# Order of the row loads, of the first constants' loads, and of the work around the first scores in a two-layer attention and experts kernel

**Trace summary.** How to read it: one execution, slowest core, us unless ns; L and a number is a source line. 1 busy time by engine, 2 the same in 40 slices (tenths; PEclk the granted TensorE clock), 3 DMA queues, 4 the chain that set the end, 5 groups by cost and what they waited for, 6 DMA issues and landing times.

```text
span 1754.8 us, 49765 instructions
## 1 busy us (share of the span) xinstructions
PE 1647.1 (94%) x19349; PEld 1185.7 (68%) x19353; DVE 982.6 (56%) x2079; ACT 988.9 (56%) x2043; POOL 827.7 (47%) x906
## 2 busy tenths in 40 slices
PE   7899999999999999999999899888888999999996
PEld 5544455555547998988787566555556999996664
DVE  6688898777772222222999676444443222226785
ACT  5666666766664444444555466555455444445773
POOL 7233588777773544543122102555553555552322
PEclk9999999999999999999999999999999999999999
DMA  9900003000015777774342100111112323223433
GB/s 337 395 2 2 14 28 96 29 24 29 29 38 161 228 222 223 222 225 128 106 135 77 52 3 14 38 37 36 36 35 57 85 83 98 85 64 89 118 103 92
DMA packets 172423, 170.05 MB, mean 97 GB/s; under 512 B 20800, under 2 KB 139584, under 8 KB 169248
## 3 DMA queue, kind: packets, MB, share of 16 engines
q1 hardware_dynamic: 151440, 128.76, 24.4%
q0 software_dynamic: 16832, 34.64, 5.7%
q10 hardware_dynamic: 3920, 3.46, 0.7%
HBM read 97.16 MB, written 69.63 MB: 95 GB/s over the span
## 4 chain that ended last, share of the span: by engine, by line
PE 76%; issue 6%; DVE 5%; POOL 3%; ACT 3%; another core or an unknown queue 3%; DMA 2%; SPq 2%; ACTq 0%; DVEq 0%; POOLq 0%
PE ps L1797 12%; PE ps L1788 12%; PE ps L1591 10%; PE ps L1615 4%; PE ps L1747 4%; PE ps L1555 4%; PE ps L1719 3%; PE ps L1682 3%; PE ps L1836 3%; PE ps L1824 3%; PE ps L1751 3%; PE ps L1556 2%; PE ps L1728 2%; ACT s_PX L852 2%
## 5 line engine op out<-in xcount | busy, mean ns | idle before, releaser
L595 POOL DMA_INDIRECT xd<-s_XN,s_slots x256 | 250.9, 980 | 138.3 <-issue 73.8
L786 ACT ACTIVATE s_S<-ps 128x512 f32<-128x512 f32 x384 | 210.0, 595 | 153.0 <-PE ps L1591 142.7
L1452 DVE TENSOR_TENSOR s_PP<-ps,s_S 128x1024 f32<-128x1024 f32 x192 | 234.6, 1222 | 91.6 <-PE ps L1591 57.4
L852 ACT ACTIVATE s_PX<-ps,s_scl 128x1024 f32<-128x1024 f32 x128 | 135.6, 1110 | 204.1 <-PE ps L1728 204.1
L1591 PE MATMUL ps<-s_QM,s_KK 32*128 32x512 f32 x1536 | 244.4, 644 | 5.1 <-ACT s_S L786 4.8
L1302 DVE TENSOR_REDUCE s_RS<-ps 128x8 f32<-128x1024 f32 x128 | 150.8, 1219 | 158.2 <-remote 84.3
L612 POOL DMA_INDIRECT yd<-s_Y,s_to x142 | 135.9, 957 | 147.9 <-DVE s_to L1389 108.6
L867 ACT ACTIVATE s_HH<-ps,s_LG 128x256 f32<-128x256 f32 x284 | 123.8, 473 | 145.1 <-PE ps L1788 144.9
L628 POOL TENSOR_SCALAR_AFFINE_SELECT s_S<-s_S 128x1024 f32<-128x1024 f32 x128 | 140.5, 1098 | 125.9 <-ACT s_S L786 118.2
L612 POOL DMA_INDIRECT yd<-s_XN,s_to x128 | 122.5, 957 | 132.0 <-DVE s_to L1389 104.8
L867 ACT ACTIVATE s_XN<-ps,s_b1s 128x256 f32<-128x256 f32 x256 | 113.0, 473 | 126.4 <-PE ps L1788 122.3
(11 more groups left out here) (220 smaller groups left out, 3021.9 us busy)
## 6 DMA issues: line engine op xcount, KB each, us to landing
s_W<-in_up_w SPq DMA_DIRECT2D x71, 256.0 KB
s_W<-in_down_w SPq DMA_DIRECT2D x71, 256.0 KB
s_X<-xd SPq DMA_DIRECT2D x135, 132.0 KB
xd<-s_zero SPq DMA_DIRECT2D x16, 1056.0 KB, 18.1
s_YG<-yd SPq DMA_DIRECT2D x32, 256.0 KB, 3.7
s_XN<-yd SPq DMA_DIRECT2D x32, 256.0 KB, 4.0
yd<-s_zero SPq DMA_DIRECT2D x7, 1056.0 KB, 27.5
s_DBt<-in_down_b SPq DMA_DIRECT2D x71, 64.0 KB
```

Of the source, the lines that this page charges most:

```text
L595: e.indirect_dma_start(out=xd, out_offset=bass.IndirectOffsetOnAxis(ap=m.slots[:, k, i:i + 1], axis=0), in_=m.XNp[:, i, 0:C + 1], in_offse ...
L786: e.mul(m.S1[u % 3][:, t * 512:(t + 1) * 512], m.PA[:, t * 512:(t + 1) * 512], 1.0 / 64.0).then_inc(s.ev1, 1)
L852: e.activation(m.PX[hp][:, 2 * half:2 * half + 2, :].rearrange("p r n -> p (r n)"), m.ps[:, (2 + 2 * half) * 512:(4 + 2 * half) * 512], AC ...
L1452: e.tensor_tensor(m.PP[u % 4][:], m.PB[u % 2], m.S1[u % 3][:], ALU.mult).then_inc(s.prod, 1)
```

**Old kernel.**

- time, median of 3: 1744.53 us (1744.06 to 1747.9)
- profiled execution, its own time: 1756.03 us
- its span: 1754.8 us
- TensorE busy: 1647.1 us, 94% of the span
- VectorE busy: 982.6 us, 56%
- ScalarE busy: 988.9 us, 56%
- GpSimd busy: 827.7 us, 47%
- DMA moved: 170.05 MB, mean 97 GB/s; 337 and 395 GB/s in the first two of 40 slices
- chain that ended last: TensorE 76%, issue 6%, VectorE 5%, GpSimd 3%, ScalarE 3%, DMA 2%

**Reference program.**

```python
x = L0_attn_x                                     # (32, 256, 128)
xn = _layernorm(x)
s = _L0_attn_ref(xn, Wq1, Wk1, Wq2, Wk2, Wv, Wout)
g = _silu(_L0_ffn_ref(xn, gate_w, bias, up_w, up_b, down_w, down_b, sw_up, ...))
x = x + s * g
xn = _layernorm(x)
s = _L1_attn_ref(xn, q_w, k_w, v_w, o_w, o_b, unity_scale)
g = _silu(_L1_ffn_ref(xn, wg, w1, b1, w2, b2))
x = x + s * g

# first attention: 16 heads of 8 channels, no softmax
s1 = einsum('bqhd,bkhd->bhqk', rotary(q1), rotary(k1))
s2 = einsum('bqhd,bkhd->bhqk', rotary(q2), rotary(k2))
pattern = where(causal, s1 / D * (s2 / D), 0.0)
y = einsum('bhqk,bkhd->bqhd', pattern, v) @ Wout.T

# first experts: top 2 of 8, with gelu, and a shared expert
scores = sigmoid(xf @ gate_w + bias)
top_scores, top_idx = top_k(scores, 2)            # normalised to sum 1
up = einsum('th,ehi->tei', xf, up_w) + up_b
eo = einsum('tei,eih->teh', gelu(up), down_w) + down_b
out = shared * 0.1 + einsum('teh,te->th', eo * 0.1, w)
out = out / (max(abs(out)) + 1e-06)
```

**Patch.** In `expert_rows` the load of block i + 5's rows is issued ahead of the weights of block i + 4, where before the rows of block i + 4 were issued behind the weights of block i + 4. In `sync_program` the loads of `W0` and `cs` go behind the second of eight input chunks. VectorE makes the four masked copies of the first batch's first queries in the new `first_masks`; ScalarE makes those of its second queries earlier. ScalarE's copy of the first values, two routing constants' loads, the load of `upb` and a cast of the identity move behind the first scores' copy.

```diff
--- before.py
+++ after.py
@@ -454,11 +454,12 @@
         load(i)
     if n == 0:
         first_stage_loads(e, m, s)
+    load(4)
     for i in range(x.n):
+        if i + 5 < x.n:
+            load(i + 5)
         if n == 0 and 1 <= i < x.n - 4:
             expert_weights(e, m, s, i + 4)
-        if i + 4 < x.n:
-            load(i + 4)
     for k in range(4):
         e.wait_ge(Y[k], 32 * len(range(k, x.n, 4)))
 
@@ -537,8 +538,9 @@
     e.dma_start(m.VG[:, 0:P], a["w0"][:, 8 * P:9 * P]).then_inc(s.wv0, 16)
     for k in range(8):
         e.dma_start(m.XN[:, 8 * k:8 * k + 8, :], m.xv[:, 8 * k:8 * k + 8, :]).then_inc(s.x[k], 16)
-    e.dma_start(m.W0, a["w0"][:, 0:8 * P].rearrange("c (m n) -> c m n", m=8)).then_inc(s.w0, 16)
-    e.dma_start(m.cs[:], a["c_cs"]).then_inc(s.w0, 16)
+        if k == 1:
+            e.dma_start(m.W0, a["w0"][:, 0:8 * P].rearrange("c (m n) -> c m n", m=8)).then_inc(s.w0, 16)
+            e.dma_start(m.cs[:], a["c_cs"]).then_inc(s.w0, 16)
     e.wait_ge(s.zero_ready, 1)
     for k in range(8):
         e.wait_ge(s.x[k], 16)
@@ -917,7 +919,8 @@
             ins.then_inc(s.norm_a, 1)
         if k == 9:
             e.wait_ge(s.const, 96)
-            query_masks(e, m, s, 0, 0, range(4))
+            e.wait_ge(s.qm, 1)
+            query_masks(e, m, s, 0, 1, range(4))
         if k >= 2:
             g = 2 * (k - 2)
             e.wait_ge(s.vl, g + 1)
@@ -925,11 +928,6 @@
             e.copy(values_kept(m, g), values_banks(m, g)[:, :, :, 0:P]).then_inc(s.va, 1)
         if 2 <= k < 9:
             turned_copies(e, m, s, k - 1)
-    query_masks(e, m, s, 0, 1, range(4))
-    value_copy(e, m, s, 0)
-    e.copy(m.identb[:], m.ident[:])
-    e.dma_start(m.upb[:], a["up_b"].rearrange("e (p j) -> p e j", j=4)).then_inc(s.upb, 16)
-    route_consts(e, m, s, m.r0)
     for u in range(-1, NU + 4):
         v, b = u % 6, u // 6
         if v == 2 and u >= 0:
@@ -940,12 +938,17 @@
         if u < 0:
             e.wait_ge(s.gate, 1)
             e.activation(m.SC[:], m.SC[:], ACT.Exp, scale=-1.0).then_inc(s.gate_exp, 1)
+            value_copy(e, m, s, 0)
+            e.dma_start(m.upb[:], a["up_b"].rearrange("e (p j) -> p e j", j=4)).then_inc(s.upb, 16)
+            route_consts(e, m, s, m.r0)
             continue
         if b + 1 < NB:
             if v in (0, 1):
                 query_masks(e, m, s, b + 1, 0, (2 * v, 2 * v + 1))
             if v in (3, 4):
                 query_masks(e, m, s, b + 1, 1, (2 * v - 6, 2 * v - 5))
+        if u == 2:
+            e.copy(m.identb[:], m.ident[:])
         if v == 2 and b >= 1:
             e.wait_ge(s.pv, 3 * b)
             e.copy(m.RS[:, (b - 1) * 256:b * 256], m.PS[6][:, 0:256]).then_inc(s.yt, 1)
@@ -1246,6 +1249,15 @@
         e.tensor_tensor(m.KK[b % 2][:, x // 2, :], rt[:, 0:256], rt[:, 256:512], ALU.add).then_inc(s.ka, 1)
 
 
+def first_masks(e, m, s):
+
+    e.wait_ge(s.rq, 1)
+    e.wait_ge(s.const, 96)
+    for j in range(4):
+        i = e.tensor_scalar(m.QM[0][:, 0, j, :], m.RQ[0][:], m.mk[j], None, ALU.mult)
+    i.then_inc(s.qm, 1)
+
+
 def end_dve(e, m, s, o, g, k):
 
     U, YG, X, am = m.U[g % 2], m.YG[g % 3], m.XB[g % 5], m.am[g % 2]
@@ -1434,6 +1446,7 @@
         if k >= 3:
             rotate(e, m, s, (k - 3) // 4, (k - 3) % 4)
     logits_kept(e, m, s, 6)
+    first_masks(e, m, s)
     logits_kept(e, m, s, 7)
     rotate(e, m, s, 1, 1)
     gate = gate_first(e, m, s, o)
```

**Forecast.** TensorE was taken to bound the kernel nearly everywhere; gains of 7.5 (experts' rows), 2.7 (layer norm) and 2 us (first scores) made 12 us off 1744.5, so 1732.5 us, between 1726 and 1740.

**Outcome.** The edit hardly moved the run time (-0.38%).

The changed kernel took 1738.46 us (median of 5 runs, 1736.68 to 1739.61) beside 1744.53 us of the kernel before: a ratio of 0.9962, 95% interval 0.9949 to 0.9974. It is faster by 6.1 us, where 12 us were forecast; 1738.46 us lies inside the forecast's range of 1726 to 1740.

What follows compares the result with a forecast made beforehand.

Steps and rivals of the forecast that it cites:

- The experts' term: First experts' blocks: issuing each block's rows earlier, ahead of the weights, recovers 7.5 us of 8.2 us lost.
- strongest way to a slower kernel: Late weights hold each experts' block 0.1 us; delayed inputs and issues cost 2 us over their gain: 1753 us; slower 0.03.
- One step within it: First experts: each block's rows are issued one block (3.73 us) earlier, ahead of the weights.
- The layer norm's term: Layer norm: earlier constants end a 4.0 us TensorE wait, delayed inputs cost 1.3 us: 2.7 us gained.
- the first scores' term: First attention scores: ScalarE's copy directly follows the logits, ending TensorE's 2.2 us idle; 2 us counted despite DMA issues before the second copy.

**Why the forecast's direction was right and its size was not.**

**The main cause.** The kernel is faster because the first experts' rows now land before TensorE wants them. With the reordering of the row loads alone (each issued before the weights that were ahead of it) the kernel took 1736.75 us beside 1744.25, 7.5 us less (ratio 0.9948, 0.9930 to 0.9967), while all other parts of the change without it gave 2.0 us, which can't be told from nothing (0.9989, 0.9973 to 1.0006). The stretch from the second block to the end of these experts takes 270.9 us in both traces with the old order and 262.8 to 262.9 us in the six with rows issued earlier. Before, TensorE waited for rows in 11 of the 71 blocks by the trace, and 17 blocks started late, by 7.6 us together; now none waits for rows. The same loop loads the rows of the second experts too, but TensorE waited for no rows there, before or after. That the time came out inside the range of 1726 to 1740 us, 6 us above the 1732.5 forecast, is owed to this one part.

**The experts' term was right.** 7.5 us were forecast to be recovered out of 8.2 us lost. The time gave 7.5 us (5.8 to 12.2 by its interval) and the trace 8.1. The transfers had room: in slices 14 to 18 of the page they moved 223 to 234 GB/s where it had been 222 to 228, and TensorE never waited for weights. So the forecast's strongest way to a slower kernel, in which late weights hold each block, didn't occur.

**One step within it was wrong, without harm.** The forecast had the rows issued one block (3.73 us) earlier. They are issued two blocks earlier: in the old order rows went out behind their own block's weights, in the new one ahead of the weights of the block before theirs. From issue to use there are now 11.8 us instead of 4.6 by the median over the blocks. With rows one block earlier only, the stretch was 262.8 us as well and the time 1735.83 us beside 1745.56, so the second block of lead buys nothing.

**The layer norm's term was about the right size in part by luck.** The constants for the first projection are now loaded ahead of six of the eight input chunks. 2.7 us were forecast, as a 4.0 us wait for constants less 1.3 us for inputs that come 2 us later. The first scores came 2.3 us earlier (52.13 us against 54.46). But without that wait the values' products started only 0.8 us earlier (22.37 against 23.13): ScalarE's copy that they need came 2.0 us later (21.74 against 19.72), behind the delayed inputs, and TensorE idled 1.59 and 1.78 us there. So the delayed inputs cost 3.2 of the 4.0 us, where 1.3 were forecast. The other 1.6 us come from TensorE's clock: these products took 2.12 us, where they had taken 3.69 at the lower level (granted clock 1.00 and 0.82 between 18 and 26 us). With the same order of loads but the work around the first scores as before, that stretch had a clock of 0.64 behind an idle time of 2.34 us (1.6 to 2.0 us in the others), the products took 3.99 us, and the first scores stood at 54.53 us: nothing gained. The four other traces with the new order of loads have them at 52.1 to 52.5 us, the three with the old order at 54.46, 54.90 and 56.25 us. The Trainium skill, page "TensorE: Matmul & The Clock Gate", section "What's actually happening" of Part 1, says that the throttled state is the default and that activity releases it. The trace agrees: the wait of 4.0 us before, and waits of 2.2 us at the first scores, are followed by the lower clock.

**The step that failed is the first scores' term.** TensorE may write the next scores only when ScalarE has copied the first ones, and this copy now comes ahead of three DMA issues of ScalarE. The forecast said that these issues would stand ahead of the second copy, and still counted 2 us of gain. Measured, nothing was left: from the first scores to TensorE's first product with the values it took 14.15 us before (12.8 to 14.2 in three further traces with the old order of this work) and 15.0, 14.9 and 16.0 us with the change. The early first copy turned a wait of 2.20 us into one of 0.77, but the three issues (0.41, 1.51 and 1.26 us) held ScalarE, and TensorE then waited 2.22 us for the second copy and ran at a granted clock of 0.74 between 55 and 67 us, much as before (0.72). So the change moved the wait by one unit of work and didn't remove it. With these issues moved to step 12 of the attention, at 86 us, this stretch took 9.9 us, the clock stayed at 1.00, and the kernel took 1732.98 us, 3.0 us less than the changed kernel beside it, or 11.3 us less than before. The forecast of 12 us thus describes nearly this kernel, and not the one that was given. The time agrees that this work brought nothing: with the row loads and the constants' loads new and this work as before, the kernel took 1734.23 us beside 1745.56 (0.9933, 0.9916 to 0.9949), no slower than with it. The Trainium skill, page "DMA: Bandwidth & Descriptors", section "Issuing engines are not separate DMA queues", calls the sequencer's time to initiate a DMA usually small relative to the DMA itself. The trace agrees: the three issues took 0.41, 1.51 and 1.26 us and their transfers 25.3, 27.5 and 28.6 us to landing. They cost time because TensorE waited behind the issues, and nothing waited for the landings.

**What stays open.** The traces give 8.1 us in the experts and 1.5 us at the first weighing earlier, 9.6 us together, and the two timings 6.1 and 8.3 us. (Over all traces the first weighing stands at 67.1 to 68.4 us with the front's changes and at 67.9 to 69.1 with the old front, 0.9 us apart in the mean, so 1.5 us is uncertain.) The interval of the second (6 to 13 us) holds 9.6 us, that of the first (4.5 to 8.9 us) doesn't. Behind the first experts, at the start of the second attention, TensorE's granted clock over 22 us was 0.61 to 0.77 in the six traces with the new order of rows, and 0.92 and 0.84 over the same part of the work in the two with the old order. It may give some of the gain back. But from the shared expert to the first transposes of the second experts' rows the traces with the old order took 526.1 and 519.0 us and those with the new one 520.5 to 523.4 us, so that no loss can be shown. No run isolated it.

**What to carry to other kernels.**

Compare, for each load in a loop, the time from its issue to its use with the time that it takes to land: here a median of 4.6 us (3.8 to 6.2) against 4.1 to 4.9 us for the seven row transfers on the chain made about every fourth block late, by 0.1 to 0.8 us, and one more block of lead (3.73 us) removed that. When a copy that TensorE waits for is moved ahead of other work on an in-order engine, look at the next copy too: what was jumped over now stands in front of that one. A DMA issue can hold its engine for more than a microsecond (1.51 us here); put it where nobody waits for that engine.

**What the runs showed of the hardware that was not expected.**

How long a DMA issue holds its engine differed up to fourfold between loads of the same array. ScalarE's issues of the two routing constants took 1.51 and 1.26 us between 54 and 58 us, and 1.51 and 1.01 us when moved to 86 us; at both places the stores of zeros kept the DMA engines busy all the time (share 1.00 from 54 to 58 us and 1.02 from 84 to 89 us). The later loads of the same two arrays, issued by SyncE at a DMA share of 0.16, took 0.34 and 0.42 us. That busy DMA engines lengthen the issue is argued from this, not tested: the issuing engine differs too, and the issue of the up biases took 0.41 and 0.39 us at the same shares of 1.00 and 1.02. SyncE had issued its last store of zeros by 67 us, so a second engine that issues at the same time isn't needed for the 1.51 us at 86 us. In the first experts of the kernel before SyncE's issues differed as well: the same kind of bias load took 0.33 us at 660.25 and 1.20 us at 679.04. ScalarE's timeline with the issues moved, and SyncE's in the changed kernel:

```profile
85.86 0.39 ACTq L951 DMA_DIRECT2D s_upb<-in_up_b  x1
...
86.27 1.51 ACTq L748 DMA_DIRECT2D s_r0low<-in_c_low  x1
...
87.81 1.01 ACTq L749 DMA_DIRECT2D s_r0ones<-in_c_ones  x1
```

```profile
808.38 0.34 SPq L560 DMA_DIRECT2D s_r1low<-in_c_low  x1
808.77 0.42 SPq L561 DMA_DIRECT2D s_r1ones<-in_c_ones  x1
```

TensorE's clock made a short wait dearer than its own length. In the changed kernel the eight score products at 60.71 us, behind the wait of 2.22 us, took 2.47 us, where such eight took 1.14 us at 73.64 us at the full clock. The same code isn't always met alike: over the same 22 us at the start of the second attention two executions of the changed kernel had a granted clock of 0.61 and 0.77.

```profile
950.00:972.00 22.00, 15.68 (x127) 10.08 (x126) 15.15 (x41) 7.13 (x19) 1.03 (x1) 0.61 0.05 14
```

```profile
950.00:972.00 22.00, 14.68 (x138) 9.92 (x137) 16.43 (x43) 8.06 (x21) 1.03 (x1) 0.77 0.05 14
```
